# Layer 0 attention heads on row tiles with the output projection inside, and a reordered start of the layer 2 heads

### Which function is being tuned?

```python
# layer 0: 16 heads of width 16, causal, fourth power in place of softmax
a = jnp.einsum('bhnd,bhmd->bhnm', q, k) ** degree        # degree = 4
a = jnp.tril(a)
denom = jnp.sum(a, axis=-1, keepdims=True)
o = jnp.einsum('bhnm,bhmd->bhnd', a / denom, v)          # then @ w_out, added to x
# layer 2: 16 heads of width 128; q, k, v pass a causal convolution of 4 taps and a silu
q = silu(conv(x @ Wq)); k = silu(conv(x @ Wk)) * D ** (-0.5); v = silu(conv(x @ Wv))
# gated delta rule over the tokens, with decay alpha and step beta from x @ Wa, x @ Wb
Sn = a_ * St - b_ * err * k_                             # err = St k_ - v_
o_ = Sn @ q_                                             # layer norm, gate, @ Wo
```

### Which lines change?

In layer 0 the key copies hold one head in each strip of 32 rows (every second head, so that four heads fill the four strips), one copy for a group of four heads in place of four copies. The scores of a head are a matmul over its strip of 32 rows, with the two heads of a pair on two row tiles. The buffers of squares go from 3 to 4, those of fourth powers from 4 to 6, the score banks stay 3; values and transposes stand one quad later in TensorE's order. The transposes of `o`, the output projection and the addition to x come into the same stage, at its end. In layer 2 the small copies go to the start of VectorE's program, ScalarE no longer waits for them, and the convolution and silu of head 0's values go from the prologue into the loop; the exponentials of the first decay matrix stand ahead of the gate.

```diff
@@ l0_attention, stage l0_heads: buffers
         o = sb("o", [P, TILES, D])
+        oT = sb("oT", [P, KC, TOKENS])
...
-            own_k = [st.sb(f"own_k{i}", [P, ROWS, TOKENS]) for i in range(2)]
-            NB = 3
+            own_k = [st.sb(f"own_k{i}", [P, TOKENS]) for i in range(2 * KC)]
+            NP = 3
+            NB = 4
...
-            NF = 4
+            NF = 6
...
-            ps_s = [st.ps(f"ps_s{i}", [P, 2, HALF]) for i in range(NB)]
+            ps_s = [st.ps(f"ps_s{i}", [P, 2, HALF]) for i in range(NP)]
...
+            ps_turn = [ps_s[2][:, i, :] for i in range(2)]
+            ps_out = [ps_s[b // 2][:, b % 2, :] for b in range(BATCH)]
...
+            LAST_GROUP = QUADS - BATCH
...
+            def heads_of(ap, group):
+
+                chunk = ap[:, :, group // 2 * P // HEAD:(group // 2 + 1) * P // HEAD, :]
+                return chunk.rearrange("p t (j e) d -> p t j e d", e=2)[:, :, :, group % 2, :]
@@ TensorE
                 def scores(n):
-                    group, b, heads = place(n)
-                    for i, j in enumerate(heads):
-                        pe.wait_ge(own_ready, ROWS * group + j + 1)
-                        if n >= NB and i == 0:
-                            pe.wait_ge(squared, n - NB + 1)
-                        q = qkT[:, group // 2, b * SEQ:(b + 1) * SEQ]
-                        k = own_k[group % 2][:, j, b * SEQ:(b + 1) * SEQ]
-                        pe.matmul(ps_s[n % NB][:, i, 0:2 * P], k[:, 0:P], q, start=True, stop=True)
-                        mm = pe.matmul(ps_s[n % NB][:, i, 2 * P:3 * P], k[:, P:2 * P], q[:, P:2 * P],
-                                       start=True, stop=True)
+                    group, b, strips = place(n)
+                    pe.wait_ge(own_ready, group + 1)
+                    if n >= NP:
+                        pe.wait_ge(squared, n - NP + 1)
+                    for k in range(2):
+                        for i, j in enumerate(strips):
+                            rows = slice(WIDE * j, WIDE * (j + 1))
+                            mm = pe.matmul(ps_s[n % NP][:, i, 2 * k * P:(2 + k) * P],
+                                           own_k[group][rows, b * SEQ + k * P:b * SEQ + (k + 1) * P],
+                                           qkT[rows, group // 2, b * SEQ + k * P:(b + 1) * SEQ], start=True, stop=True)
                     mm.then_inc(scored, 1)
...
+                def turn_o(b):
+                    pe.wait_ge(o_ready, LAST_GROUP + b + 1)
+                    if b == 0:
+                        pe.wait_ge(squared, PAIRS)
+                    if b >= 2:
+                        pe.wait_ge(oT_ready, b - 1)
+                    for c in range(KC):
+                        for i in range(2):
+                            tr = pe.transpose(ps_turn[b % 2][:, (2 * c + i) * P:(2 * c + i + 1) * P],
+                                              o[:, 2 * b + i, c * P:(c + 1) * P], core.ident[:])
+                    tr.then_inc(o_turned, 1)
+
+                def project(b):
+                    pe.wait_ge(oT_ready, b + 1)
+                    for i in range(2):
+                        t = 2 * b + i
+                        for c in range(KC):
+                            mm = pe.matmul(ps_out[b][:, i * D:(i + 1) * D], oT[:, c, t * P:(t + 1) * P],
+                                           held.w_out[:, c, :], start=(c == 0), stop=(c == KC - 1))
+                    mm.then_inc(projected, 1)
...
-                for m in range(QUADS + 2):
+                pe.wait_ge(held.out_loaded, 16)
+                for m in range(QUADS + 5):
                     if m < QUADS:
                         scores(2 * m)
                         scores(2 * m + 1)
-                    if 1 <= m <= QUADS:
-                        values(m - 1)
-                    if m >= 2:
-                        turn(m - 2)
+                    if 2 <= m < QUADS + 2:
+                        values(m - 2)
+                    if 3 <= m < QUADS + 3:
+                        turn(m - 3)
+                    if QUADS <= m < QUADS + BATCH:
+                        turn_o(m - QUADS)
+                    if m > QUADS:
+                        project(m - QUADS - 1)
@@ ScalarE
+                for m in range(QUADS + 5):
+                    if 3 <= m < QUADS + 3:
+                        take(m - 3)
+                    if m < QUADS:
+                        square(2 * m)
+                        square(2 * m + 1)
+                    if m > QUADS:
+                        take_turned(m - QUADS - 1)
@@ VectorE
-                def keep_own(group, j):
-                    if group >= 2 and j == 0:
-                        dve.wait_ge(scored, 8 * (group - 1))
-                    c = group // 2
-                    e = ROWS * (group % 2) + j
-                    dve.tensor_scalar(own_k[group % 2][:, j, :], qkT[:, KC + c, :], own[:, e:e + 1], None, ALU.mult)\
+                def keep_own(group):
+                    e = group % 2
+                    dve.tensor_scalar(own_k[group][:], qkT[:, KC + group // 2, :], own[:, e:e + 1], None, ALU.mult)\
                         .then_inc(own_ready, 1)
...
-                for j in range(ROWS):
-                    keep_own(0, j)
...
-        oT = sb("oT", [P, KC, TOKENS])
-        turn_stage(nc, core, "l0_turn_o", o, KC, oT)
-        project_stage(nc, core, "l0_project", oT, held)
+                keep_own(0)
+                for m in range(QUADS + 6):
+                    if 4 <= m < QUADS + 4:
+                        normalise(m - 4)
+                    if m < QUADS:
+                        fourth_power(2 * m)
+                        fourth_power(2 * m + 1)
+                        if m < 3:
+                            keep_own(m + 1)
+                    if m >= QUADS + 2:
+                        add_x(m - QUADS - 2)
@@ layer 2 heads: ScalarE
-            act.wait_ge(constants_ready, 13)
+            act.wait_ge(constants_ready, 9)
...
             silu(0, K)
             silu(0, Q)
-            silu(0, V)
+            exps(0, 0)
             for half in range(2):
                 take_gate(0, half)
-            exps(0, 0)
             exps(0, 1)
...
                     take(p, K, "k", 0)
+                silu(h, V)
                 if h >= 1:
-                    silu(h, V)
                     act.wait_ge(read["b12"], nth["b12", "o", h - 1])
@@ layer 2 heads: VectorE (the affine and eye copies stood after log_rows before)
+            dve.wait_ge(affine.loaded, affine.all)
+            dve.tensor_scalar(gain[:], gain[:], 0.5, None, ALU.mult).then_inc(affine_ready, 1)
+            dve.tensor_scalar(offset[:], offset[:], 0.5, None, ALU.mult).then_inc(affine_ready, 1)
+            for q in BLOCKS:
+                for c in range(2):
+                    for pair in range(2):
+                        at = pair * PAIR + 2 * P
+                        last = dve.tensor_copy(first_of[c][q, at:at + BK], core.ident[q, q])
+                last.then_inc(eyes_ready, 1)
             dve.wait_ge(asked.loaded, asked.all)
...
-            dve.wait_ge(constants_ready, 13)
-            for which in CONV_ORDER:
+            dve.wait_ge(constants_ready, 9)
+            for which in (K, Q):
...
                 query_key(0, h)
-                if late:
-                    convolve(h, V, 2)
+                for j in range(2 if late else 0, TAPS - 1):
+                    convolve(h, V, j)
@@ kernel: constants
-    a["head_rows"] = np.kron(np.eye(P // HEAD), np.ones((HEAD, 1))).astype(np.float32)
+    a["head_rows"] = np.tile(np.kron(np.eye(2), np.ones((HEAD, 1))), (P // (2 * HEAD), 1)).astype(np.float32)
```

More of the change, by code:

```diff
@@ L1070, in l0_attention @@
             o_ready = st.sem("o_ready")
+            o_turned = st.sem("o_turned")
+            oT_ready = st.sem("oT_ready")
+            projected = st.sem("projected")
             PAIRS = BATCH * HEADS // 2
             QUADS = PAIRS // 2
+            LAST_GROUP = QUADS - BATCH
             block = st.block()
@@ L1113, in values @@
                             mm = pe.matmul(ps_o[WIDE * j:WIDE * (j + 1), k * P:2 * P],
-                                           v1[:, 2 * b + k, ROWS * group + j, :],
+                                           heads_of(v1, group)[:, 2 * b + k, j, :],
                                            fourth[(2 * m + j // 2) % NF][:, j % 2, 2 * k * P:(2 + k) * P],
@@ L1143, in take, with square, take_turned @@
                     act.copy(raw[m % 2][:], ps_o[:, 0:SEQ]).then_inc(raw_ready, 1)
[L1145 to L1153, removed]
+                def square(n):
+                    act.wait_ge(scored, n + 1)
+                    if n >= NB:
+                        act.wait_ge(fourth_ready, n - NB + 1)
+                    act.activation(squares[n % NB][:].rearrange("p i k n -> p i (k n)"),
+                                   ps_s[n % NP][:, :, 0:3 * P], ACT.Square).then_inc(squared, 1)
+                def take_turned(b):
+                    act.wait_ge(o_turned, b + 1)
```

(38 more changed lines are left out.)

### Where does the old version spend its time?

How to read it: one execution, slowest core, us unless ns; L and a number is a source line. 1 busy time by engine, 2 the same in 40 slices (tenths; PEclk the granted TensorE clock), 3 DMA queues, 4 the chain that set the end, 5 groups by cost and what they waited for, 6 DMA issues and landing times. The chain is left out here.

```text
span 1952.6 us, 39548 instructions
## 1 busy us (share of the span) xinstructions
PE 1692.6 (87%) x15045; PEld 1132.9 (58%) x15045; DVE 1228.6 (63%) x3360; ACT 830.6 (43%) x1860; POOL 552.8 (28%) x731
## 2 busy tenths in 40 slices
PE   4886779986899986776699999999999797869989
PEld 2445555564457564454366766667667684654556
DVE  7778541435465435774679899999898527743461
ACT  5523321311574311232567777777777202321120
POOL 5532310322353222373322222122221003740000
PEclk9897999998899998798899999999999898889999
DMA  8000000421600422694101010010110127951000
GB/s 323 1 1 1 1 1 0 146 94 65 261 2 1 142 95 80 213 322 180 55 24 35 24 41 30 26 44 24 35 35 24 43 70 210 312 203 39 0 3 22
DMA packets 54127, 157.53 MB, mean 81 GB/s; under 512 B 12565, under 2 KB 27065, under 8 KB 49670
## 3 DMA queue, kind: packets, MB, share of 16 engines
q1 hardware_dynamic: 44054, 129.82, 19.9%
q0 software_dynamic: 9888, 25.20, 3.9%
HBM read 116.34 MB, written 40.48 MB: 80 GB/s over the span
## 5 line engine op out<-in xcount | busy, mean ns | idle before, releaser
L2825 DVE SCALAR_TENSOR_TENSOR l_heads_taps<-l_heads_padded,l2a_conv,l_heads_taps 128x1024 f32<-128x1024 f32 x144 | 185.6, 1298 | 11.0 <-ACT l_heads_taps L2663 9.2
L2428 PE MATMUL l_heads_ps_p<-xnT,l2a_w 128*128 128x512 f32 x256 | 128.6, 617 | 3.1 <-ACT l_heads_taps L2663 3.1
L2428 PE MATMUL l_heads_bank<-xnT,l2a_w 128*128 128x512 f32 x256 | 127.4, 611 | 0.0
L173 PE MATMUL norm_turn<-zeros,ident 128*128 128x512 f32 x110 | 57.0, 671 | 41.2 <-PEq L67 41.2
L3050 POOL TENSOR_TENSOR l_heads_e<-l2a_table,l_heads_row 128x512 f32<-128x512 f32 x32 | 34.5, 1078 | 188.4 <-DVE l_heads_first L2835 169.5
L164 ACT ACT_TABLE_LOAD x9 | 11.5, 1283 | 172.5 <-PEq L67 172.5
L3061 POOL TENSOR_SCALAR l_heads_rstd<-l_heads_mean_var 128x8 f32<-128x8 f32 x16 | 3.9, 244 | 261.2 <-DVE l_heads_mean_var L2902 261.2
L1967 POOL TENSOR_TENSOR l_heads_e<-l_heads_e,l_heads_inverse 128x128 f32<-128x128 f32 (+1 forms) x128 | 60.8, 506 | 51.5 <-DVE l_heads_inverse L2126 51.5
L2081 ACT ACTIVATE l_heads_e<-l_heads_logit,l_heads_shift 128x128 f32<-128x128 f32 (+1 forms) x128 | 56.6, 443 | 24.0 <-DVE l_heads_shift L2112 24.0
L173 PEld LDWEIGHTS norm_turn<-zeros,ident 128*128 128x128 f32 x110 | 22.6, 214 | 70.9 <-issue 70.9
L2428 PEld LDWEIGHTS l_heads_ps_p<-xnT,l2a_w 128*128 128x128 f32 x256 | 43.5, 194 | 32.2 <-issue 25.5
(11 more groups left out here) (701 smaller groups left out, 4625.3 us busy)
## 6 DMA issues: line engine op xcount, KB each, us to landing
l_results<-zeros SPq DMA_DIRECT2D x24, 512.0 KB, 5.6
l_ffn_a_w_in<-in_l_in_w SPq DMA_DIRECT2D x8, 1536.0 KB, 11.0
l_ffn_b_w_in<-in_l_in_w SPq DMA_DIRECT2D x8, 1536.0 KB, 11.2
l2a_w<-in_l_w_heads SPq DMA_DIRECT2D x16, 512.0 KB, 3.8
l_heads_row<-l_rows SPq DMA_DIRECT2D x16, 512.0 KB, 3.7
l_ffn_a_w_out<-in_l_out_w SPq DMA_DIRECT2D x8, 768.0 KB, 9.1
l_ffn_a_w_in<-l_results SPq DMA_DIRECT2D x8, 768.0 KB, 7.1
l_ffn_b_w_out<-in_l_out_w SPq DMA_DIRECT2D x8, 768.0 KB, 9.4
```

What stands on the lines that cost most here:

```text
L173: pe.matmul(turn[:, i % KC, (i // KC) % HALVES, :], core.ident[:], core.zeros[:, 0:HALF], start=True, stop=True)
L2428: mm = pe.matmul(out, w[b][:, which, c, :], core.xnT[:, c, half * HALF:(half + 1) * HALF], start=(c == 0), stop=(c == KC - 1))
L2825: dve.scalar_tensor_tensor(out=taps[which][:], in0=padded[which][:, :, j:j + SEQ], scalar=conv[p % 2][:, which, j:j + 1], in1=taps[which][ ...
```

### How long did it take before?

| what | value |
|---|---|
| median of 3 runs (lowest, highest) | 1951.39 us (1944.21, 1959.74) |
| profiled execution, its span | 1954.33 us, 1952.6 us |
| busy over the span: PE, DVE, ACT, POOL | 87%, 63%, 43%, 28% |
| layer 0 heads, from 183.5 to 268.6 us: PE, DVE, ACT, POOL busy | 64.82, 48.08, 30.37, 32.93 us of 85.10; granted clock 0.94 |
| first and last squaring on ACT (L1150, 32 of them) | start at 184.3 and 262.0 us |
| division on DVE (L1163 and L1168) | 3.2 and 5.7 us in all |
| transpose and projection stages, from 268.6 to 281.2 us | PE busy 10.79 us of 12.60; granted clock 0.84 |
| layer 2 heads, from 1016 to 1051 us: PE, DVE, ACT, POOL busy | 34.69, 31.86, 27.11, 8.90 us of 35.00; granted clock 1.00 |

### What was predicted before the run?

The prediction took layer 0 to be paced by an engine loop through TensorE's scores, then by VectorE. Gains of 33 us (layer 0) and 4 us (layer 2) sum to 37 us, giving 1914 us, 8 times in 10 within 1902 to 1930.

### Faster or slower?

Change in run time: -2.5%.

The changed kernel takes 1905.33 us, the median of 4 runs (1894.90 to 1909.93), against 1953.54 us for the one before in the same comparison: a ratio of 0.9751 with a 95% interval of 0.9703 to 0.9800, so about 48 us faster. The profiled spans differ by 48.8 us (1952.6 and 1903.8).

The account below looks back on a forecast made before the run.

Parts of the forecast that it names:

- a loop between engines: Layer 0 heads: a loop between engines with TensorE's scores in it sets the pace, 5.0 us for a quad.
- the scores on TensorE: Layer 0: four heads' scores take 2.6 us of a quad's 5.0; strips of 32 rows bring 1.1 us or less.
- 2.9 us for a quad forecast: Layer 0 after the change: VectorE's 2.7 us with handovers makes 2.9 us for a quad.
- the strongest way to a slower end: Layer 0 and stages behind: TensorE at half clock needs 5.0 us for a quad, head 0's values delay ScalarE; about 1975 us.
- the pace at 2.7 us: Layer 0: VectorE's fourth powers, division and four key copies make 43 us over 16 quads, 2.7 us each.
- the milder danger: Layer 0: GpSimd slowed by VectorE, at 3.4 us for a quad and 1922 us.
- the 33 us forecast for the pace: Layer 0 heads: 2.1 us saved on each of 16 quads, 33 us.
- The tail: End of layer 0: gains little; projections' 7.14 us and transposes remain, waits may eat two stage boundaries of about 1 us.
- the term that was mis-sized: Layer 2: first decay product about 10 us sooner, of which 4 us are counted as gain.
- the 4.9 us of the moved convolutions: Layer 2: these return in head 0's loop, where TensorE waits for VectorE's levels.
- the layer 0 term: Layer 0: a saving of 33 us from the quads' pace, with little from the tail.
- The layer 2 term: Layer 2: a gain of 4 us from the earlier first decay product, less convolutions returning in head 0's loop.

### Why the time was right and the reason only in part

**The main cause.** The change is 48 us faster, and the largest single part, 21.0 us, comes from the new order of TensorE's work in the layer 0 heads (values and transposes issued one quad later, a quad being four heads of one batch entry, with ScalarE's copies and the division moved to match and six buffers of fourth powers in place of four). Put alone into the kernel before, it shortened the layer 0 stretch from 167.2 to 146.2 us. Before, a quad took 5.04 us because a chain was closed across four engines: transposes, scores of the first pair, squares, triangle, fourth power, division, and the next transposes. Each link waited for the last, and TensorE had about 1.2 us of waits in every turn. The row tiles are the second part: with full rows put back into the changed kernel the stretch grew by 10.2 us, and in the old order it shrank by 10.1 us (to 157.1) where added matmuls kept TensorE near its whole clock (0.97). So the two parts nearly add up to the 33.45 us.

**The step that failed.** The prediction saw that a loop between engines set the pace, and then named only one link of it that the change shortens, the scores on TensorE (2.6 us for four heads, to fall to 1.1), as if the other links would overlap by themselves; the new order has no term in its sum. Row tiles did shorten the scores, to 0.95 us. But row tiles alone, in the old order, made the kernel 0.4% slower (ratio 1.0041, 1.0024 to 1.0058). In the other direction, scores over all 128 rows in the changed kernel cost 10.2 us of the 33.45 only, and a quad then took 3.78 us, which is TensorE's own work. So most of the saving is the opened chain and not the shorter link. Adding up busy times per engine came close for the state after the change (2.9 us for a quad forecast, 3.05 in the steady part), in part by luck, since waits make up the rest there, and it could not say which part of the change leads there.

**Why row tiles alone lost.** TensorE had less to do in a chain that was no shorter elsewhere, and was granted 0.50 of its clock, 1.2 GHz, through the whole stage. Three added matmuls of zeros for each quad brought the clock to 0.97 and the squarings from 82.4 to 69.9 us, and that kernel is 0.6% faster than the one before (0.9939, 0.9922 to 0.9955). The prediction had named half a clock as the strongest way to a slower end, at 1975 us, a figure for which it gives no working. In the changed kernel the half clock was there too, 0.51 in the first 16 us of the stage, and did little harm: GpSimd was busy for 15.02 of those 16.2 us, and the eleventh squaring started 17.2 us after the first, where the new order alone, at whole clock, needed 17.3 us.

**What sets the pace now.** Again a chain of waits, closed over two quads: transposes, scores, squares, triangles, fourth power, division and the next transposes but one take 6.10 us, twice 3.05. VectorE, which the prediction took for the pace at 2.7 us, is the fullest engine with 2.57 us of work in 3.05, but it waits for GpSimd's triangles (2.26 us), those for ScalarE, that for TensorE, and TensorE for VectorE's division (0.97 us in every turn). The mean of a fourth power went from 962 to 1066 ns and that of a triangle from 538 to 667 ns when both engines came to be busy for more of the time, which is the milder danger that the prediction named (GpSimd slowed by VectorE). It may be why only 28.8 of the 33 us forecast for the pace came; no run takes it away. The Trainium skill says in "TensorEngine Tiling (Array Packing)", section "PSUM Bottleneck", that tiling speeds up TensorE and not the emptying of PSUM, so that the emptying may become the limit. The trace agrees that the limit leaves TensorE (busy for 11.91 of 17.50 us), but not that it goes to the emptying: ScalarE, which reads the scores out of PSUM, was busy for 10.40 of the 17.50 us. In "SBUF — State Buffer", section "SBUF: two separate sides", the Trainium skill says that VectorE and GpSimd share a port pair that a GpSimd operation, or a VectorE operation with two SBUF inputs against a GpSimd one that reads SBUF, holds for the whole instruction. The fourth power has two SBUF inputs, and the longer triangles beside it fit that; no run here isolates it.

**The tail.** Counted as nothing in the forecast, it gave 3.9 us (19.5 to 15.5 us from the last squaring to the next norm). Projections of the first batch entries run while the last ones are divided, and two stage boundaries are gone. Part of it is not the moved projection: before, this stretch ran at a granted clock of 0.82, after at 1.00, and with the new order alone, at 1.00 and with the projection in its own stage, it took 18.3 us.

**Layer 2: the term that was mis-sized.** The forecast was that head 0's first decay product, with which the loop of heads starts, comes 10 us sooner and that 4 us of it last to the end; measured were 14.3 and 12.1. ScalarE's first copies out of the projections were forecast some 5 us sooner and started 7.1 us sooner (16.2 us after the norm's start in place of 23.4); putting VectorE's small copies of identity blocks (the eye copies) back to their old place, with ScalarE waiting for them, delayed the first product by 7.6 us and made the stage 5 to 10 us longer. And the prediction took the 4.9 us of the moved convolutions as lost again in head 0's loop, while from the first product to the end of the stage only 2.2 us more were spent than before (14.3 less 12.1). Putting the convolutions of head 0's values back alone delayed the first product by 7.1 us. How much of either reaches the end is open: stages with the same layer 2 code differed by up to 5.2 us (688.95 to 694.11 with the old code, 677.09 and 681.56 with the new), so that the term is 7 to 17 us by these runs, above the 4 in any case.

**The sum.** 33 + 4 = 37 us were forecast and 48 measured, inside the range at 1905 us. That the layer 0 term was right in size (33.45) is in part luck: its pace was over-counted (33 for 28.8), and its tail and start under-counted (0 for 3.9 and for 0.8). The layer 2 term was too small by 8, and 3.3 us came from stages whose code did not change, which is less than the runs of one kernel differ (1894.90 to 1909.93).

### What carries over to other kernels?

When no engine is busy all the time, follow one turn of the loop in the timeline and add up its links: shortening one link gives at most that link, while issuing the waiting instruction one step later can open the loop. With the new order alone the busiest engine was then the bound (TensorE, busy for 53.81 of 57.00 us); once its work was shortened too, the loop closed again over two turns, so follow the turn anew after each step. Test the parts of a combined change alone, in the old surroundings: here the row tiles lost time by themselves. Before work is taken off TensorE in a loop that waits, look at the clock that it is granted, since the matmuls that remain may run at half speed.

### What did the runs show of the hardware?

TensorE's granted clock stayed at 0.50 for a whole stage of 80 us of the kernel with row tiles alone, in which it was busy for 52.15 of 79.5 us at that clock and its longest listed wait was 2.15 us; filling the waits with three matmuls of zeros for each quad was enough for 0.97. The changed kernel entered its stage at 0.51 too and was at 1.00 after about 20 us, with no filling.

A pair of triangles on GpSimd took 0.77 us while VectorE was idle and 1.40 us beside a fourth power and the division behind it (GpSimd's and VectorE's timelines in the run with row tiles alone):

```profile
227.44 0.77 POOL L1091 TENSOR_SCALAR_AFFINE_SELECT l_heads_squares<-l_heads_squares 128x256 f32<-128x256 f32 x2 [3.56 <-ACT l_heads_squares L1155]
228.41 1.40 POOL L1091 TENSOR_SCALAR_AFFINE_SELECT l_heads_squares<-l_heads_squares 128x256 f32<-128x256 f32 x2 [0.21 <-ACT l_heads_squares L1155]
```

```profile
228.23 0.96 DVE L1190 TENSOR_TENSOR l_heads_fourth<-l_heads_squares 128x768 f32<-128x768 f32 x1 [3.24 <-POOL l_heads_squares L1091]
```
